# A row of logits by way of DRAM, and a new order for GpSimd's work in a graph layer with routed attention

### Which function is being tuned?

```python
# layer 1, on the layernorm of x
q = xn @ wq;  k = xn @ wk
alpha = softmax(relu(q @ k.T) * (adj != 0), axis=1)
x = x + alpha @ (xn @ weight)
# layer 2, on the layernorm of the new x
gate = sigmoid(xn2 @ Wg)                       # one logit per token
_, idx = top_k(gate, 128)                      # half of the tokens
sel = xn2[idx]
o = attention(sel @ Wq, sel @ Wk, sel @ Wv, heads=16) @ Wo
x[idx] += o * gate[idx]
```

### What was edited?

The logits go into a tile of their own, from there to DRAM, and come back as one row broadcast to all partitions. The comparison and the scatter by rank move from the end of period t to the beginning of period t+1. TensorE's two transposes of the logits are gone, and the pattern of tie follows the new order of the row. GpSimd's low half of o and of the first exponentials stand behind the wait for alpha_lo instead of ahead of it, the low halves of xn come first behind that wait, and the other three exponentials' halves come after the second normalisation. SyncE's transposes follow the same order. Weight maxima and scales of the first four periods stand in other places (left out below), TensorE's output projection of a steady batch is one piece, and the drain at the end projects and normalises in another order.

```diff
@@ tiles
-        z = [routed_row[:, c, DIM:DIM + 1] for c in range(TC)]
...
+        z_scratch = [nc.dram_tensor(f"z_scratch{i}", [TOKENS], fp32).ap() for i in range(2)]
+        z_row = sb("z_row", [P, TOKENS])
+        z_pair = sb("z_pair", [P, TC])
+        z = [z_pair[:, c:c + 1] for c in range(TC)]
...
@@ SyncE
                 if gnn and t + 2 < BATCHES:
                     sp.wait_ge(al_masked_ready, t + 1)
                     load_adj(t + 2, t % 2)
-                if late:
+                if nxt:
+                    turn_x(0, t, (t + 1) % 2, xn_hi_ready)
+                    turn_x(1, t, (t + 1) % 2, xn_lo_ready)
+                if late and t < BATCHES:
                     turn_o(h)
                 if turned:
                     turn_e(f, 0)
-                    turn_e(f, 1)
-                if nxt:
-                    turn_x(0, t, (t + 1) % 2, xn_hi_ready)
-                    turn_x(1, t, (t + 1) % 2, xn_lo_ready)
                 if gnn:
                     sp.wait_ge(x_mid_ready, t * TC + TC)
                     sp.dma_start(out_view[t], x_mid[t % 2][:, :, :]).then_inc(out_stored[t % 2], 16)
                     if t + 2 < BATCHES:
                         load_x(t + 2, t % 2)
-                if 0 <= f < BATCHES:
-                    load_picked(f)
+                if 0 <= f < BATCHES - 2:
+                    load_picked(f, f % 2)
+                if gnn:
+                    sp.wait_ge(z_ready, t * TC + TC)
+                    sp.dma_start(z_scratch[t % 2].rearrange("(p c) -> p c", c=TC), z_pair[:, :]).then_inc(z_written, 16)
                 if turned:
-                    turn_e(f, 2)
-                    turn_e(f, 3)
+                    turn_e(f, 1)
+                if gnn:
+                    sp.wait_ge(z_written, t * 16 + 16)
+                    if t:
+                        sp.wait_ge(rank_ready, t * TC)
+                    sp.dma_start(z_row[:, :], z_scratch[t % 2].partition_broadcast(P)).then_inc(z_row_loaded, 16)
+                if turned:
+                    for i in range(2, GROUPS):
+                        turn_e(f, i)
...
@@ GpSimd
+                if attn:
+                    buf_a, _ = slot(half, par, 1)
+                    if late:
+                        buf_h, half_h = slot(half, par, 3)
+                        pool.wait_ge(picked_loaded[buf_h], half_h * 16 + 16)
+                    pool.wait_ge(rank_int_ready, a + 1)
+                    pool.wait_ge(xn2_lo_ready, a * TC + TC)
+                    pool.tensor_tensor(rank_row[:, :], rank_int[:, :], route_base[:, :], ALU.add)\
+                        .then_inc(rank_row_ready, 1)
+                    pool.drain()
+                    for c in range(TC):
+                        pool.indirect_dma_start(route[buf_a], bass.IndirectOffsetOnAxis(
+                            ap=rank_row[:, c:c + 1].bitcast(mybir.dt.uint32), axis=0), routed_row[:, c, :], None)\
+                            .then_inc(routed, 16)
                 if nxt:
                     inverse_std(0, g + 1, moments1_ready, var1_ready, rstd1_ready)
-                if late:
+                if second(t):
+                    weight_low(3)
+                def outputs_normalised():
...
+                if late:
+                    outputs_normalised()
+                if draining(t):
+                    for i in range(GROUPS):
+                        e_low(f, i)
+                if late and not gnn:
+                    output_low()
                 if past:
...
                     pool.indirect_dma_start(out_rows, bass.IndirectOffsetOnAxis(
                         ap=picked_row[buf][:, :].bitcast(mybir.dt.uint32), axis=0), gated[buf][:, :], None,
                         compute_op=ALU.add).then_inc(gated_added[buf], 16)
-                if late:
-                    pool.wait_ge(o_hi_ready, h + 1)
-                    pool.tensor_tensor(o_s[1][:, :], o_norm[:, :, :].rearrange("p h d -> p (h d)"), o_s[0][:, :],
-                                       ALU.subtract).then_inc(o_lo_ready, 1)
-                if tail and not final(t):
-                    e_low(f, 0)
-                    if gnn:
-                        pool.wait_ge(alpha_lo_ready, g * TC + TC)
-                    for i in range(1, GROUPS):
-                        e_low(f, i)
+                if gnn and not first(t):
+                    pool.wait_ge(alpha_lo_ready, g * TC + TC)
                 if nxt:
-                    if not first(t):
-                        pool.wait_ge(alpha_lo_ready, g * TC + TC)
-                    if second(t):
-                        weight_low(4)
                     for c in range(TC):
                         pool.wait_ge(xn_hi_ready, g * TC + c + 1)
                         pool.tensor_tensor(xn_s[1][:, c, :], xn[:, c, :], xn_s[0][:, c, :], ALU.subtract)\
                             .then_inc(xn_lo_ready, 1)
-                if first(t):
-                    pool.wait_ge(alpha_lo_ready, TC)
-                    weight_low(3)
+                if late and gnn:
+                    output_low()
+                if tail and gnn:
+                    e_low(f, 0)
                 if gnn:
                     inverse_std(1, g, moments2_ready, var2_ready, rstd2_ready)
-                    if tail:
-                        buf_f, half_f = slot(half, par, 2)
-                        pool.wait_ge(picked_loaded[buf_f], half_f * 16 + 16)
-                    pool.wait_ge(rank_int_ready, g + 1)
-                    pool.wait_ge(xn2_lo_ready, g * TC + TC)
-                    pool.tensor_tensor(rank_row[:, :], rank_int[:, :], route_base[:, :], ALU.add)\
-                        .then_inc(rank_row_ready, 1)
-                    pool.drain()
-                    for c in range(TC):
-                        pool.indirect_dma_start(route[par], bass.IndirectOffsetOnAxis(
-                            ap=rank_row[:, c:c + 1].bitcast(mybir.dt.uint32), axis=0), routed_row[:, c, :], None)\
-                            .then_inc(routed, 16)
+                if second(t):
+                    pool.wait_ge(xn2_ready, g * TC + TC)
+                    weight_low(5)
+                if tail and gnn:
+                    pool.wait_ge(xn2_ready, g * TC + TC)
+                    for i in range(1, GROUPS):
+                        e_low(f, i)
 
             periods(period, pool.Fori)
@@ VectorE, start of a period
                 if tail:
-                    for i in range(GROUPS):
-                        score_bounds(f, i)
+                    score_bounds(f, 0)
+                    score_bounds(f, 1)
+                if attn:
+                    dve.wait_ge(z_row_loaded, a * 16 + 16)
+                    for c in range(TC):
+                        dve.scalar_tensor_tensor(out=cmp_junk[:, c, :], in0=z_row[:, :], scalar=z[c],
+                                                 in1=tie[:, c, :], op0=ALU.subtract, op1=ALU.is_gt,
+                                                 accum_out=rank[:, c:c + 1]).then_inc(rank_ready, 1)
+                    dve.tensor_copy(routed_row[:, :, DIM], z_pair[:, :]).then_inc(z_kept, 1)
+                    dve.wait_ge(rank_ready, a * TC + TC)
+                    dve.tensor_scalar(rank_int[:, :], rank[:, :], float(TOKENS - 1), None, ALU.min)\
+                        .then_inc(rank_int_ready, 1)
+                if tail:
+                    score_bounds(f, 2)
+                    score_bounds(f, 3)
...
@@ VectorE, end of a period
                 if gnn:
-                    dve.wait_ge(z_psum, g + 1)
-                    for c in range(TC):
-                        dve.scalar_tensor_tensor(out=cmp_junk[:, c, :], in0=ps_z[:, 0:TOKENS], scalar=z[c],
-                                                 in1=tie[:, c, :], op0=ALU.subtract, op1=ALU.is_gt,
-                                                 accum_out=rank[:, c:c + 1]).then_inc(rank_ready, 1)
-                    dve.wait_ge(rank_ready, g * TC + TC)
-                    dve.tensor_scalar(rank_int[:, :], rank[:, :], float(TOKENS - 1), None, ALU.min)\
-                        .then_inc(rank_int_ready, 1)
                     for c in range(TC):
                         low(xn2_s[1][c], xn2[:, c, :], xn2_s[0][c], xn2_hi_ready, g * TC + c + 1,
                             xn2_lo_ready)
...
@@ TensorE
-                def logit_rows(b):
-                    pe.wait_ge(z_ready, b * TC + TC)
-                    for c in range(TC):
-                        last = pe.transpose(ps_z[:, c * P:c * P + P], z[c].to_broadcast([P, P]), ident[:, :])
-                    last.then_inc(z_psum, 1)
...
                 if second(t):
-                    logit_rows(0)
+                    weight_bounds(3)
                 if late and not final(t):
                     if not (isinstance(h, int) and h == 0):
                         pe.wait_ge(gated_ready, h)
-                    pe.wait_ge(rank_ready, g * TC)
+                    pe.wait_ge(x_mid_ready, g * TC)
                     attention_output(h)
```

(196 more changed lines are left out.)

39 lines of the change are left out of this document (17 added, 22 removed).

### Where does the old version spend its time?

How to read it: one execution, slowest core, us unless ns; L and a number is a source line. 1 busy time by engine, 2 the same in 40 slices (tenths; PEclk the granted TensorE clock), 3 DMA queues, 4 the chain that set the end, 5 groups by cost and what they waited for, 6 DMA issues and landing times.

```text
span 1074.9 us, 26720 instructions
## 1 busy us (share of the span) xinstructions
PE 954.6 (89%) x10006; PEld 657.0 (61%) x10006; DVE 843.9 (79%) x1930; ACT 589.5 (55%) x1771; POOL 484.7 (45%) x617
## 2 busy tenths in 40 slices
PE   8768899999999999999999999999999999999754
PEld 4445676666667666666666666666666666666432
DVE  7768788888887888888878888888788888886722
ACT  2335565566665555666655556666555566655541
POOL 1333244555444454554444545544445455444431
PEclk9989899999999999999999999999999999999986
DMA  8323366756664666556646665566566655665542
GB/s 312 100 78 90 99 149 148 138 132 118 143 147 120 153 146 137 126 119 143 147 122 153 146 137 122 122 143 147 122 155 145 138 121 123 142 140 104 107 69 30
DMA packets 307370, 140.68 MB, mean 131 GB/s; under 512 B 270848, under 2 KB 279040, under 8 KB 307328
## 3 DMA queue, kind: packets, MB, share of 16 engines
q1 hardware_dynamic: 297024, 113.84, 47.4%
q0 software_dynamic: 9728, 25.24, 10.3%
q10 hardware_dynamic: 576, 1.05, 0.3%
HBM read 32.80 MB, written 42.01 MB: 70 GB/s over the span
## 4 chain that ended last, share of the span: by engine, by line
PE 67%; DVE 21%; issue 5%; ACT 4%; POOL 1%; POOLq 0%; DMA 0%; DVEq 0%; ACTq 0%; SPq 0%
PE bank L1030 60%; DVE al_bias L922 8%; ACT al_exp L655 3%; PE bank L1165 2%; DVE al_relu L919 2%; DVE alpha_lo L712 2%; DVE al_masked L913 2%; DVE y_lo L710 2%; PE bank L1133 2%; DVE alpha_hi L937 2%; PE bank L1057 1%; PE bank L1135 1%; PE bank L1126 1%; DVE w_max L720 1%; DVE al_rec L934 0%
## 5 line engine op out<-in xcount | busy, mean ns | idle before, releaser
L577 ACT ACTIVATE e<-bank,s_bias,unscale 128x128 f32<-128x128 f32 x512 | 228.5, 488 | 40.1 <-DVE s_bias L837 40.1
L460 POOL TENSOR_TENSOR e_s<-e,e_s 128x512 f16<-128x512 f32 x124 | 156.7, 1288 | 97.6 <-DVE alpha_lo L712 94.2
L1030 PE MATMUL bank<-sel_t,w_hi 128*128 128x128 f16 x2048 | 157.3, 220 | 0.3 <-DVE w_bound L746 0.3
L1030 PEld LDWEIGHTS bank<-sel_t,w_hi 128*128 128x128 f16 x2048 | 127.3, 98 | 7.4 <-DVE w_bound L746 0.3
L577 ACT ACTIVATION_READ_ACCUMULATOR e<-bank,s_bias,unscale 128x1 f32 x512 | 120.4, 235 | 0.0
L536 ACT ACTIVATE q_t_hi<-bank 128x512 f16<-128x512 f32 x32 | 19.1, 597 | 157.1 <-PE bank L1030 157.1
L520 POOL TENSOR_TENSOR rank_row<-rank_int,route_base 128x2 int32<-128x2 int32 x32 | 6.3, 197 | 208.6 <-DVE routed_row L710 181.6
L1030 PE MATMUL bank<-sel_t,w_lo 128*128 128x128 f16 x1024 | 99.7, 220 | 0.0
L1030 PE MATMUL bank<-y_hi,alpha_hi 128*128 128x512 f16 x128 | 41.2, 406 | 63.3 <-DVE y_lo L710 63.2
L833 DVE TENSOR_REDUCE s_max<-bank 128x4 f32<-128x512 f32 x128 | 87.5, 683 | 0.0
L1030 PE MATMUL bank<-w_hi,o_t 128*128 128x512 f16 x256 | 69.4, 396 | 19.7 <-DMA o_t<-o_s 19.0
(11 more groups left out here) (146 smaller groups left out, 2342.3 us busy)
## 6 DMA issues: line engine op xcount, KB each, us to landing
x_in<-in_x SPq DMA_DIRECT2D x32, 512.0 KB, 4.8
out<-x_mid SPq DMA_DIRECT2D x32, 512.0 KB, 3.3
adj_in<-in_adj_t SPq DMA_DIRECT2D x32, 256.0 KB, 2.7
e_t<-e_s SPq DMA_TRANSPOSE x124
w_raw<-in_gnn_wk_t ACTq DMA_DIRECT2D x4, 256.0 KB, 5.4
w_raw<-in_gnn_wq_t SPq DMA_DIRECT2D x4, 256.0 KB, 4.7
w_raw<-in_gnn_w SPq DMA_DIRECT2D x1, 1024.0 KB, 10.8
w_raw<-in_wq SPq DMA_DIRECT2D x1, 1024.0 KB, 11.5
```

Source lines behind the costliest of these rows:

```text
L460: pool.tensor_tensor(e_s[1][:, i, :], e[:, i, :, :].rearrange("p k n -> p (k n)"), e_s[0][:, i, :], ALU.subtract).then_inc(e_lo_ready, 1)
L577: last = act.activation(e[:, i, j, :], ps_scores[i][:, j * P:j * P + P], ACT.Exp, bias=s_bias[:, h:h + 1], scale=unscale_scores, accum_out ...
L1030: last = pe.matmul(dst, lhs(l, k), rhs(r, k), start=(n == 0 and k == 0), stop=(n == 2 and k == steps - 1))
```

### What were the times without the change?

| | before |
|---|---|
| time of the profiled execution | 1076.67 us |
| span of its trace | 1074.9 us |
| PE (TensorE) busy | 954.6 us, 89% |
| DVE (VectorE) busy | 843.9 us, 79% |
| ACT (ScalarE) busy | 589.5 us, 55% |
| POOL (GpSimd) busy | 484.7 us, 45% |
| share of the chain that ended last | PE 67%, DVE 21%, issue 5%, ACT 4% |
| DVE al_bias (L922), 128x2 elements | 32 instructions, 83.7 us |
| 160 to 960 us: PE busy, DVE busy, granted clock | 743.59 us, 662.38 us, 0.99 |
| 1000 to 1060 us: PE busy | 37.16 us (18.64 + 18.52) |

### What happened to the run time?

The kernel needs nearly the same time, 0.44% more.

The kernel after takes 1083.74 us (median of 8 runs, 1080.42 to 1086.87), the kernel before 1078.47 us in as many runs (1076.07 to 1081.17). The ratio is 1.0044, with a 95% interval of 1.0026 to 1.0063: slower by 0.4%.

What follows compares the result with a forecast made beforehand. TensorE was taken to bound the steady periods, with one hole in each, waiting for y_lo. From 1078.6 us, minus 70 (ceiling), minus 6 (drain), plus 28 (returning stalls), gave 1031 us, range 1010 to 1062.

Steps and rivals of the forecast that it cites:

- GpSimd held al_bias up: VectorE's al_bias, 128x2 elements, takes 2.97 us because GpSimd works on the same memory; the change makes it some tenths.
- The hole behind y_lo: TensorE's wait for the low half of y, 63.2 us over 30 waits; about 2.5 us leave VectorE's chain, closing it.
- A ceiling of about 70 us: Most to be gained on TensorE: 63.2 us of waiting for y_lo plus 30 x 0.22 us of logit transposes.
- stalls of 0.9 us a batch, 28 us in all: Loss from the logits' DRAM write and read ahead of xqk_lo, later e_t transposes, and o_t behind two xn transposes.
- The drain wins back some of the waiting for o_t, 6 us: At the end, pieces overlap anew and win back, say, 6 of the 19.0 us of waiting for o_t.
- The way to end slower: Round trip 4 us late each period, about 3 us new TensorE wait in 30 periods: about 1092 us; slower, chance 0.09.

### Why was the prediction wrong?

The forecast was 1031 us, and the kernel took 1083.74, against 1078.47 us before. The main cause: the logits' way through DRAM closed a ring of dependences from batch to batch that is 30.75 us long in the batch read. It runs from the write of the logits (3.4 us) over the read of the row (4.0 us), the ranks, xqk_lo (the low half of an operand that TensorE needs for its next scores), the scores and values, x_mid (the batch after the first layer) and the next batch's logits back to the write. TensorE's own work, with the transposes, needs 28.26 us a batch; without the 7.4 us of the round trip the same ring would be 23.3 us (an estimate, 30.75 - 7.43), which is less. With TensorE's two transposes put back in place of the trip through DRAM, and all else as in the kernel after, it took 995.31 us, 88.4 us less.

- **GpSimd held al_bias up: right.** The forecast read the 2.97 us of al_bias, on 128x2 elements, as VectorE held up while GpSimd computes two low halves. With the halves moved behind the wait for alpha_lo, al_bias took 251 ns on average in place of 2616 ns. With the two pieces put back ahead of alpha_lo, and the logits still by way of DRAM, al_bias rose to 1402 ns and alpha_hi from 350 to 764 ns, and the kernel took 1165.8 us, 82 us more than with the change. The Trainium skill, "SBUF — State Buffer", section "Who interferes with whom", says that a VectorE instruction in a 2-port mode and a GpSimd instruction contend for one pair of ports, which goes to the one that issues first for its whole instruction, and it counts tensor_scalar among the operations that can enter such a mode. The trace agrees in that al_bias, a tensor_scalar, is stopped and not merely slowed: 2.97 us beside GpSimd against 0.23 us without. It shows neither the mode nor who asked first: the row of al_bias begins 0.10 us ahead of the first of the two GpSimd instructions and still lasts until the end of the second.
- **The hole behind y_lo closes and TensorE becomes gapless there: right.** That wait fell from 63.2 to 5.0 us.
- **A ceiling of about 70 us, 63.2 for the hole and 6.6 for the transposes: too low, and the two don't belong together.** With the transposes kept and the halves moved, the kernel took 995.3 us, 83.3 us less than the one before. Of the 81.5 us of span, 67.1 came in the 27 steady batches (30.75 to 28.26 us each), 2.3 and 4.8 us in the start and the four batches before them, 7.2 after the last al_masked. In the steady batches TensorE's idle time fell from 58.7 to 0.8 us, which is the hole; the other 9.2 us are a gain that the sum didn't have: for the same products TensorE was busy for 762.26 us in place of 771.50, at a granted clock of 1.00 in place of 0.99. That run also has the ranks in their new place and the new order of the drain; GpSimd's halves moved by themselves on the kernel before were not run. The 0.22 us a batch of the transposes are still in the 28.26. To save them the change paid 7.4 us of latency a batch.
- **The new round trip and the later transposes bring back stalls of 0.9 us a batch, 28 us in all: the step that failed.** The forecast named the right places (the row ahead of xqk_lo, the late transposes of e) but gave them a size with no working behind it, and counted them as a few gaps beside the rest. TensorE waited 55.2 us for the transposes of e and 27.8 us for xqk_lo (none and 0.3 us in the kernel before): 83.0 us, or 2.8 us in each of 30 batches. In time the trip through DRAM cost 88.4 us in place of 28. The idle time of TensorE in the 800 us of the middle was 63.2 us, and 56.4 us before: the whole gain came back. A wait inside a ring can't be counted as a stall beside the rest: everything in it adds, and 7.4 + 5.6 + 8.85 + 8.9 us is 30.75.
- **The drain wins back some of the waiting for o_t, 6 us: right.** That wait fell from 19.0 to 1.0 us. From the last al_masked (VectorE's masking of the scores, once a batch) to the end it was 8.3 us less (82.6 to 74.3 us), and 7.2 us less with the transposes back.
- **The first batches: not in the sum.** The four batches after the first took 139.6 us, and 127.5 before. In an early one (at 61.66 us) TensorE waited 8.71 us for xqk_lo. With the transposes back the four took 122.7 us, so this too is the round trip and not the new places of the weights' maxima.
- **The way to end slower: it is what happened, and its chance of 0.09 was too small.** It was named as a round trip that is late in each batch, with VectorE and the scatter behind it, and about 3 us of new waiting of TensorE in 30 batches, for 1092 us. Measured were 2.8 us a batch, and 1083.74 us. What it didn't say is that such a wait has to come in every batch, because it lies in a ring.

The write moves 1 KB and took 2.6 to 5.0 us in the chain (median 3.1), the read of the row moves 128 KB and took 3.1 to 5.4 us there (median 4.0). The Trainium skill, "DMA: Bandwidth & Descriptors", section "Anatomy of one DMA — SWDGE (gpsimd) path", gives a fixed cost of about 2.0 us for a transfer of any size on GpSimd's path. Both transfers here come from SyncE, which is another path, and both took longer than that; no run shows how much of it is fixed.

The ring closes in either of two ways, through VectorE's wait for the row or through SyncE's wait for the write. With the ranks moved behind xqk_lo, the time stayed at 1083.75 us: TensorE's wait for xqk_lo fell from 27.8 to 3.8 us, and the one for e_t rose from 55.2 to 72.2. With the read of the row moved behind the transposes of e as well, it was 1053.02 us with the same transfers as the kernel after, so it isn't less traffic that gave those 30.7 us. No run tries by itself what keeps this kernel 58 us above 995.31; its trace shows 50.9 us of waiting for y_lo, behind a scatter on GpSimd that is now late.

### What carries over to other kernels?

Before a fraction of a microsecond of TensorE work is traded for a trip through DRAM (here 0.22 us for 7.4), walk the dependences from that value once round the software pipeline back to itself and add the durations. If the sum is over the busiest engine's work for a batch (here 30.75 against 28.26 us), the sum is the new time of a batch, however much idle time the other change removes. An issuing engine that waits for the first half of a round trip also holds every transfer behind it, so moving the consumer alone may gain nothing, as it did here (1083.75 us).

### What did the runs show of the hardware?

- While GpSimd worked, more of VectorE's instructions were held than al_bias. Beside GpSimd's low halves of e, which now follow the second normalisation, the second z_junk (scalar_tensor_tensor, 128x512) took 1.64 us and the first 0.68, and the group rose from 41.5 to 73.9 us in all; xn2's low halves rose from 41.1 to 67.0 us. The run of 995.31 us has the same two figures (73.9 and 67.1), so these 58 us cost nothing there, with TensorE busy throughout, while in the kernel after z_junk lies in the ring and its part of about 1 us a batch is paid.
- With the same GpSimd pieces a few tenths of a us later against al_bias (0.9 to 1.0 us behind its start in place of less than 0.8), the hold moved from al_bias to alpha_hi: about 3 us on one instruction, or 2.5 us for two that take 0.70 without it.
- With TensorE busy for 759.22 of 760 us its granted clock was 1.00. With the holes of the kernel after it was 0.98 from 160 to 960 us, and 0.99 in the kernel before. In these runs the higher clock went with fewer holes: TensorE's busy time in the 27 steady batches was 762.26 us at 1.00, with the transposes, and 772.35 us at 0.99 in the kernel after, without them.
